# Attention scores of a graph layer: plain float32 matmuls in the two row halves of the array, in place of split float32r matmuls over both heads

## The chip, the cores and the metric

The kernel runs on one core of a Trainium2 chip. A core has five engines that run their own instruction streams and wait for each other by semaphores: PE (TensorE, the 128 x 128 matmul array), ACT (ScalarE), DVE (VectorE), POOL (GpSimd) and SP (SyncE, which here only issues DMAs). The metric is the device time of one execution in microseconds (us), the median of several runs.

## The reference

The inputs are 128 graphs with 128 tokens of 384 channels each, and a 0/1 adjacency of 128 x 128 for each graph. Six heads of 64 channels attend within a graph, along its edges; then come a projection, the residual and a layernorm without scale. All in float32:

```python
q = _heads(seq_inputs @ Wq + bq)
k = _heads(seq_inputs @ Wk + bk)
v = _heads(seq_inputs @ Wv + bv)
scores = jnp.einsum('bhqd,bhkd->bhqk', q, k) / np.sqrt(HEAD_SIZE)
bias = jnp.where(graph_mask, 0.0, NEG)[:, None]
probs = jax.nn.softmax(scores + bias, axis=-1)
ctx = jnp.einsum('bhqk,bhkd->bhqd', probs, v)
ctx = ctx.transpose(0, 2, 1, 3).reshape(seq_inputs.shape[0], seq_inputs.shape[1], H)
return ctx @ Wf + bf
...
x = _layernorm(x + _L0_gnn_ref(x, ...), axis=-1)
```

## The kernel before

**Split products.** Most matmuls run in float32r, a faster and coarser float32 format. To keep the precision, each operand is kept as two float32r parts: hi is the value cast, lo is the value minus hi. The helper `product` (L464 to L466) then issues three matmuls for one: hi times hi, lo times hi, hi times lo, all into one PSUM tile. ACT makes the hi parts, straight out of PSUM, and DVE the lo parts (L379 and L385 for q and k, L413 for the transposed probabilities, L437 for the context, L448 for x transposed, L454 for v). The transposes are matmuls in plain float32 against an identity (L489, L537). One more place is in plain float32: three matmuls at the start (L555) that project the bias of v.

**Slots.** One slot works on several graphs at different stages, so that every engine has work. The function `slot` of each engine gives its order within a slot, and `slots` runs it for the slots -5 to 129; slots 4 to 119 stand in a loop whose body is four slots. Nothing reorders the instructions of an engine. PE's order in slot n is:

1. scores of graph n, into sc_ps;
2. the six transposes of the probabilities of graph n-1, into pc_ps;
3. two of three chunks of q or k for the next pair of graphs, into a_ps and b_ps (nine products each);
4. context of graph n-1, into pc_ps;
5. the third chunk of q or k, into c_ps;
6. x of graph n+4 transposed, into a_ps; values of graph n+1, into b_ps;
7. projection of graph n-1, into o_ps.

q and k are made for two graphs at a time, over two slots: the chunks are q, k, q in one slot and k, q, k in the next (`QK_CHUNKS`). A chunk has 128 channels, so two heads: one on the partitions 0 to 63, one on 64 to 127.

**Scores, before.** k_hi and k_lo have room for 2 x 128 columns a graph and chunk. The rows of the first head stand in the first 128 columns, those of the second head in the other 128, and the rest is zero, set once by DVE at the start (L347). One matmul with q as the stationary operand (128 rows, both heads) and this moving operand of 256 columns then gives the scores of both heads. A slot takes three pairs of heads by three matmuls. PE tells DVE twice: `scores_done[0]` after two pairs, `scores_done[1]` after the third. DVE then adds the mask and takes the row maximum (`masked_max`, L368), ACT takes the exponentials in three parts, two heads each (`exps`, L286), DVE the reciprocal of the sums, POOL the scaled probabilities (L266).

**Who frees what.** ACT writes hi of a chunk (`qk_hi`: one instruction for q at L297, two of 64 rows for k at L302), DVE then lo (`qk_lo`). `qk_lo_done` tells PE both that a chunk can be used in the scores and that its PSUM tile is free. The projection waits for ctx_lo (L437), which DVE makes after ACT's ctx_hi (L324); the context waits for pt_lo (L413). In ACT's order the exponentials of heads 2 and 3 and the ctx_hi stand behind two chunks of q or k.

Of the kernel before, what the change touches and what calls it, by code (L numbers as in the profile page):

```python
# [15 lines left out]
F32 = mybir.dt.float32  # L16
# [6 lines left out]
HEAD = 64  # L23
# [71 lines left out]
def build(nc, x, adj, Wq, bq, Wk, bk, Wv, bv, Wf, bf, out):  # L95
    with ExitStack() as ctx:
# [29 lines left out]
        q_hi = sb("q_hi", [128, 2, CH, GROUP * TOK], F32R)  # L126
        q_lo = sb("q_lo", [128, 2, CH, GROUP * TOK], F32R)
# [34 lines left out]
        keys_zeroed = sem("keys_zeroed")  # L162
# [9 lines left out]
        scores_done = [sem(f"scores_done{i}") for i in range(2)]  # L172
# [6 lines left out]
        qk_hi_done = [sem(f"qk_hi_done{c}") for c in range(CH)]  # L179
# [4 lines left out]
        qk_lo_done = [sem(f"qk_lo_done{c}") for c in range(CH)]  # L184
# [86 lines left out]
        def _(act):  # L271
# [20 lines left out]
            def qk_hi(s, i):  # L292
                par, (w, c) = s.parity(2), QK_CHUNKS[s.j % 2][i]
                src = qk_ps[i][:, 0:GROUP * TOK]
                act.wait_ge(qk_done[i], s.at(3))
                if w == "q":
                    nc.scalar.activation(q_hi[:, par, c, :], src, ACT.Identity,  # L297
                                         bias=b_col["q"][:, c:c + 1]).then_inc(qk_hi_done[i], 1)
                else:
                    for h in range(2):  # L300
                        rows = slice(HEAD * h, HEAD * (h + 1))
                        last = nc.scalar.activation(  # L302
                            k_hi[rows, par, c, :, h * TOK:(h + 1) * TOK],
                            src[rows, :].rearrange("p (g t) -> p g t", g=GROUP), ACT.Identity,
                            bias=b_col["k"][rows, c:c + 1])
                    last.then_inc(qk_hi_done[i], 1)

            def slot(s):
# [6 lines left out]
                if s.qk():  # L315
                    qk_hi(s, 0)
                    qk_hi(s, 1)
# [10 lines left out]
                if s.qk():  # L328
                    qk_hi(s, 2)
# [11 lines left out]
        def _(dve):  # L341
            pc3 = pc_ps[:, 0:CH * 256].rearrange("p (c n) -> p c n", c=CH)
            k_zero = [t[rows, :, :, :, cols] for t in (k_hi, k_lo)
                      for rows, cols in ((slice(0, 64), slice(TOK, 2 * TOK)), (slice(64, 128), slice(0, TOK)))]
            for t in k_zero:
                for par in range(2):
                    last = nc.vector.memset(t[:, par].rearrange("p c g k -> p (c g) k").bitcast(F32), 0.0)  # L347
            last.then_inc(keys_zeroed, 1)
# [24 lines left out]

            def qk_lo(s, i):
                par, (w, c) = s.parity(2), QK_CHUNKS[s.j % 2][i]
                src = qk_ps[i][:, 0:GROUP * TOK]
                dve.wait_ge(qk_hi_done[i], s.at(3))
                if w == "q":
                    nc.vector.scalar_tensor_tensor(out=q_lo[:, par, c, :], in0=src, scalar=b_col["q"][:, c:c + 1],  # L379
                                                   in1=q_hi[:, par, c, :].bitcast(F32), op0=ALU.add,  # L380
                                                   op1=ALU.subtract).then_inc(qk_lo_done[i], 1)
                else:
                    for h in range(2):
# [7 lines left out]
            def slot(s):  # L391
# [27 lines left out]
                if s.qk():  # L419
                    qk_lo(s, 0)  # L420
# [182 lines left out]
```

## Time and profile before

| what | value |
|---|---|
| time, median of 3 runs | 1294.43 us (1294.23 to 1296.54) |
| span of the profiled execution | 1292.6 us, 1.8 us less than the median |
| PE (matmul) busy | 1254.1 us, 9222 instructions |
| PEld (weight load) busy | 1208.3 us, 9222 instructions |
| DVE busy | 1076.8 us |
| ACT busy | 913.9 us |
| POOL busy | 457.0 us |
| DMA | 43 GB/s over the span |

PE and PEld are two sides of one engine: each matmul has a load of its stationary operand, which can run beside the matmul ahead of it. The end of a matmul's row is modelled and rows overlap, so what a matmul costs is the distance from its start to the next start. In rows, `out<-moving,stationary` names the tiles.

### The profile page before, as it was taken

The numbers are of one execution on the slowest core, as the hardware profiler recorded it, in microseconds if no ns is written. First come the engines' busy times: TensorE is split into PE (matmuls) and PEld (weight loads), VectorE is DVE, ScalarE is ACT, GpSimd is POOL, SyncE is SP. The second block draws the span as 40 slices with busy tenths as digits, with TensorE's granted clock in tenths as the row PEclk, the third lists the DMA queues.
The fourth block names the chain that finished last, engine by engine and source line by source line (L and its number), as shares of the span: only waits on it lengthen the run. The fifth ranks groups of instructions, "written<-read, shape, count | busy, mean of one in ns | idle before, by whom it ended". The sixth has DMA issues, their size and how long they took to land.

```text
span 1292.6 us, 29893 instructions
## 1 busy us (share of the span) xinstructions
PE 1254.1 (97%) x9222; PEld 1208.3 (93%) x9222; DVE 1076.8 (83%) x3539; ACT 913.9 (71%) x2885; POOL 457.0 (35%) x647
## 2 busy tenths in 40 slices
PE   4999999999999999999999999999999999999995
PEld 3999999999999999999999999999999999999994
DVE  5788888888888888888888888888888888888885
ACT  3777677677677777777767767767767777776773
POOL 1233333333333333333333333333333333333332
PEclk9999999999999999999999999999999999999998
DMA  4011111111111111111111111111111111111100
GB/s 125 21 39 46 44 38 42 47 38 38 51 38 38 51 38 38 51 38 38 50 39 38 46 43 38 44 45 38 42 47 38 38 51 38 38 47 42 39 26 25
DMA packets 58258, 55.24 MB, mean 43 GB/s; under 512 B 23808, under 2 KB 58240, under 8 KB 58240
## 3 DMA queue, kind: packets, MB, share of 16 engines
q1 hardware_dynamic: 58240, 55.01, 14.2%
q8 instruction: 9, 0.15, 0.1%
q14 instruction: 9, 0.07, 0.0%
HBM read 29.82 MB, written 25.17 MB: 43 GB/s over the span
## 4 chain that ended last, share of the span: by engine, by line
PE 77%; ACT 14%; DVE 7%; issue 1%; DMA 1%; SPq 0%; POOL 0%; POOLq 0%; ACTq 0%; DVEq 0%
PE o_ps L464 8%; PE pc_ps L489 6%; PE b_ps L466 6%; PE b_ps L465 6%; PE b_ps L464 6%; DVE ctx_lo L437 6%; PE o_ps L466 5%; PE o_ps L465 5%; ACT ctx_hi L324 5%; ACT k_hi L302 5%; ACT probs L286 4%; PE a_ps L464 4%; PE sc_ps L465 4%; PE a_ps L466 4%; PE sc_ps L466 4%; PE sc_ps L464 4%
## 5 line engine op out<-in xcount | busy, mean ns | idle before, releaser
L312 ACT CAST pt_hi<-pc_ps 128x512 fp32r<-128x512 f32 (+1 forms) x256 | 110.1, 483 | 308.9 <-PE pc_ps L489 308.9
L286 ACT ACTIVATE probs<-neg_scores,neg_max 128x128 f32<-128x128 f32 x768 | 302.4, 396 | 7.6 <-DVE neg_max L368 1.0
L266 POOL TENSOR_TENSOR probs<-probs,prob_inv 128x768 f32<-128x768 f32 x128 | 188.4, 1472 | 322.2 <-DVE prob_inv L442 322.2
L368 DVE CUSTOM_DVE_ANT_0 neg_scores<-sc_ps,edge_bias 128x128 f32<-128x128 f32 x768 | 172.5, 287 | 17.0 <-PE sc_ps L466 15.0
L244 POOL TENSOR_TENSOR x_bf<-x_in,out_bias 128x384 f32<-128x384 f32 x128 | 128.7, 1006 | 143.2 <-DVE resid L398 125.7
L437 DVE TENSOR_TENSOR ctx_lo<-pc_ps,ctx_hi 64x384 fp32r<-64x384 f32 x256 | 141.7, 553 | 26.6 <-ACT ctx_hi L324 24.9
L464 PE MATMUL o_ps<-wf_hi,ctx_hi 128*128 128x384 f32 x384 | 143.6, 374 | 9.1 <-DVE ctx_lo L437 5.2
L257 POOL TENSOR_SCALAR var_eps<-mean_var 128x1 f32<-128x1 f32 x128 | 28.4, 222 | 345.2 <-DVE mean_var L424 345.2
L286 ACT ACTIVATION_READ_ACCUMULATOR probs<-neg_scores,neg_max 128x1 f32 x768 | 145.2, 189 | 0.0
L464 PE MATMUL b_ps<-wv_hi,xt_hi 128*128 128x384 f32 x384 | 140.9, 367 | 0.7 <-DVE k_lo L385 0.7
L413 DVE TENSOR_TENSOR pt_lo<-pc_ps,pt_hi 128x512 fp32r<-128x512 f32 (+1 forms) x256 | 130.9, 553 | 0.5 <-ACT pt_hi L312 0.5
L466 PE MATMUL o_ps<-wf_lo,ctx_hi 128*128 128x384 f32 x384 | 130.3, 339 | 0.0
L465 PE MATMUL o_ps<-wf_hi,ctx_lo 128*128 128x384 f32 x384 | 130.0, 339 | 0.0
L465 PE MATMUL b_ps<-wv_hi,xt_lo 128*128 128x384 f32 x384 | 130.0, 338 | 0.0
L466 PE MATMUL b_ps<-wv_lo,xt_hi 128*128 128x384 f32 x384 | 129.6, 338 | 0.0
L324 ACT CAST ctx_hi<-pc_ps 64x384 fp32r<-64x384 f32 x256 | 120.3, 470 | 5.6 <-PE pc_ps L466 3.4
L464 PEld LDWEIGHTS o_ps<-wf_hi,ctx_hi 128*128 128x128 f32 x384 | 72.4, 189 | 49.6 <-DVE ctx_lo L437 49.6
L464 PE MATMUL pc_ps<-pt_hi,v_hi 128*128 128x256 f32 x384 | 106.6, 278 | 4.7 <-DVE pt_lo L413 4.7
L465 PE MATMUL sc_ps<-k_hi,q_lo 128*128 128x256 f32 x384 | 108.4, 282 | 0.0
L466 PE MATMUL sc_ps<-k_lo,q_hi 128*128 128x256 f32 x384 | 108.3, 282 | 0.0
L464 PE MATMUL sc_ps<-k_hi,q_hi 128*128 128x256 f32 x384 | 108.1, 281 | 0.0
L465 PE MATMUL pc_ps<-pt_hi,v_lo 128*128 128x256 f32 x384 | 107.0, 279 | 0.0
(101 smaller groups left out, 4103.9 us busy)
## 6 DMA issues: line engine op xcount, KB each, us to landing
x_in<-in_x_dram SPq DMA_DIRECT2D x128, 192.0 KB, 2.4
out_dram<-normed SPq DMA_DIRECT2D x128, 192.0 KB, 1.9
adj_in<-in_adj_dram SPq DMA_DIRECT2D x128, 16.0 KB, 2.0
stage_q<-in_L_gnn_Wq_dram SPq DMA_DIRECT2D x1, 576.0 KB, 4.0
stage_k<-in_L_gnn_Wk_dram SPq DMA_DIRECT2D x1, 576.0 KB, 5.1
stage_v<-in_L_gnn_Wv_dram SPq DMA_DIRECT2D x1, 576.0 KB, 6.3
stage_f<-in_L_gnn_Wf_dram SPq DMA_DIRECT2D x1, 576.0 KB, 7.3
bf_row<-in_L_gnn_bf_dram SPq DMA_DIRECT2D x1, 192.0 KB, 7.2
```

The costliest lines, as they stand in the source:

```text
L244: nc.gpsimd.tensor_tensor(x_bf[:, jb, :], x_in[:, jb, :], out_bias[:], ALU.add).then_inc(x_bf_done, 1)
L266: nc.gpsimd.tensor_tensor(p, p, r, ALU.mult).then_inc(probs_done, 1)
L286: last = nc.scalar.activation(probs[:, s.half(0), cols], neg_scores[:, cols], ACT.Exp, scale=-1.0, bias=neg_max[:, s.half(0), h:h + 1], ac ...
L312: nc.scalar.copy(pt_hi[:, cols], pc_ps[:, cols]).then_inc(pt_hi_done[part], 1)
L324: last = nc.scalar.copy(ctx_hi[rows], pc3[rows, :, h * TOK:(h + 1) * TOK])
L368: last = nc.vector.tensor_tensor_reduce(out=neg_scores[:, cols], in0=sc_ps[:, cols], in1=edge_bias[:, s.half(0), :], scale=-1.0, scalar=FL ...
L413: nc.vector.tensor_tensor(pt_lo[:, cols], pc_ps[:, cols], pt_hi[:, cols].bitcast(F32), ALU.subtract).then_inc(pt_lo_done[part], 1)
L437: last = nc.vector.tensor_tensor(ctx_lo[rows], pc3[rows, :, h * TOK:(h + 1) * TOK], ctx_hi[rows].bitcast(F32), ALU.subtract)
L464: nc.tensor.matmul(out_ps, s_hi, m_hi, start=(i == 0), stop=False)
L465: nc.tensor.matmul(out_ps, s_lo, m_hi, start=False, stop=False)
L466: last = nc.tensor.matmul(out_ps, s_hi, m_lo, start=False, stop=(i == len(pairs) - 1))
L489: last = nc.tensor.transpose(pc_ps[:, cols], probs[:, s.half(1), cols], ident[:])
```

## The change

The scores are computed by six plain float32 matmuls a slot, one a head. The stationary operand is the 64 rows of q of that head, the moving one the 64 rows of its k: the heads on partitions 0 to 63 use the upper half of the array's rows, those on 64 to 127 the lower half (the built program marks them as tiles of 64 x 128 at row 0 and at row 64). Even heads write to the first PSUM bank of sc_ps, odd heads to the second. q and k are stored once, as float32 (`q_full`, `k_full`), by one ACT instruction a chunk. The lo parts, the zeroing and the wide layout of k are gone, and `qk_made`, which ACT signals, stands where `qk_lo_done` stood. There is one `scores_done` for all six heads.

```diff
-        k_hi = sb("k_hi", [128, 2, CH, GROUP, 2 * TOK], F32R)
-        k_lo = sb("k_lo", [128, 2, CH, GROUP, 2 * TOK], F32R)
+        q_full = sb("q_full", [128, 2, CH, GROUP * TOK])
+        k_full = sb("k_full", [128, 2, CH, GROUP * TOK])
...
-                if w == "q":
-                    nc.scalar.activation(q_hi[:, par, c, :], src, ACT.Identity,
-                                         bias=b_col["q"][:, c:c + 1]).then_inc(qk_hi_done[i], 1)
-                else:
-                    for h in range(2):
-                        rows = slice(HEAD * h, HEAD * (h + 1))
-                        last = nc.scalar.activation(
-                            k_hi[rows, par, c, :, h * TOK:(h + 1) * TOK],
-                            src[rows, :].rearrange("p (g t) -> p g t", g=GROUP), ACT.Identity,
-                            bias=b_col["k"][rows, c:c + 1])
-                    last.then_inc(qk_hi_done[i], 1)
+                full = q_full if w == "q" else k_full
+                nc.scalar.activation(full[:, par, c, :], src, ACT.Identity,
+                                     bias=b_col[w][:, c:c + 1]).then_inc(qk_made[i], 1)
...
+                    here = slice(h % 2 * 512 + p * TOK, h % 2 * 512 + (p + 1) * TOK)
                     last = nc.vector.tensor_tensor_reduce(
-                        out=neg_scores[:, cols], in0=sc_ps[:, cols], in1=edge_bias[:, s.half(0), :], scale=-1.0,
+                        out=neg_scores[:, cols], in0=sc_ps[:, here], in1=edge_bias[:, s.half(0), :], scale=-1.0,
...
-                    dve.wait_ge(scores_done[0], s.at(1))
-                    masked_max(s, 0)
-                    masked_max(s, 1)
-                    long_met(dve, s, keys_zeroed, 1)
-                    dve.wait_ge(scores_done[1], s.at(1))
-                    masked_max(s, 2)
+                    dve.wait_ge(scores_done, s.at(1))
+                    for p in range(CH):
+                        masked_max(s, p)
...
-                pe.wait_ge(qk_lo_done[CH - 1], s.at(2 if s.j % 2 == 0 else 1))
+                pe.wait_ge(qk_made[CH - 1], s.at(2 if s.j % 2 == 0 else 1))
                 if s.after(1):
                     pe.wait_ge(masked[CH - 1], s.at(0))
                 for p in range(CH):
-                    last = product(sc_ps[:, p * 256:(p + 1) * 256],
-                                   [(q_hi[:, par, p, here], q_lo[:, par, p, here],
-                                     k_hi[:, par, p, s.half(0), :], k_lo[:, par, p, s.half(0), :])])
-                    if p >= 1:
-                        last.then_inc(scores_done[p - 1], 1)
+                    for half in range(2):
+                        rows = slice(HEAD * half, HEAD * (half + 1))
+                        last = nc.tensor.matmul(sc_ps[:, half * 512 + p * TOK:half * 512 + (p + 1) * TOK],
+                                                q_full[rows, par, p, here], k_full[rows, par, p, here],
+                                                start=True, stop=True)
+                last.then_inc(scores_done, 1)
```

On PE, in the loop, between the projection of one slot and the first chunk of q or k, these instructions stood (line, operation, out<-moving,stationary, size of the output, semaphores waited for):

```order
L464 MATMUL sc_ps<-k_hi,q_hi 128x256 [waits masked2,qk_lo_done2]
L465 MATMUL sc_ps<-k_hi,q_lo 128x256
L466 MATMUL sc_ps<-k_lo,q_hi 128x256
L464 MATMUL sc_ps<-k_hi,q_hi 128x256
L465 MATMUL sc_ps<-k_hi,q_lo 128x256
L466 MATMUL sc_ps<-k_lo,q_hi 128x256
L464 MATMUL sc_ps<-k_hi,q_hi 128x256
L465 MATMUL sc_ps<-k_hi,q_lo 128x256
L466 MATMUL sc_ps<-k_lo,q_hi 128x256
L489 MATMUL pc_ps<-ident,probs 128x128 [waits ctx_lo_done,probs_done]
L489 MATMUL pc_ps<-ident,probs 128x128 x5
```

Now the same place reads:

```order
L420 MATMUL o_ps<-wf_lo,ctx_hi 128x384
L435 MATMUL sc_ps<-k_full,q_full 128x128 [waits masked2,qk_made2]
L435 MATMUL sc_ps<-k_full,q_full 128x128 x5
L446 MATMUL pc_ps<-ident,probs 128x128 [waits ctx_lo_done,probs_done]
L446 MATMUL pc_ps<-ident,probs 128x128 x5
L456 REGISTER_ALU
L420 MATMUL a_ps<-xt_hi,wk_hi 128x256 [waits xt_lo_done]
```

Nine matmuls with 256 columns became six with 128, and the neighbours are the same. On DVE, in a slot with the chunks k, q, k, what stood between the row statistics and the transposed x was:

```order
L418 BN_STATS stats<-resid 128x6 [waits resid_done]
L385 SCALAR_TENSOR_TENSOR k_lo<-a_ps,bk_col,k_hi 64x2x128 [waits qk_hi_done0]
L385 SCALAR_TENSOR_TENSOR k_lo<-a_ps,bk_col,k_hi 64x2x128
L424 BN_AGGR mean_var<-stats 128x2 [waits stats_done,keys_zeroed]
L379 SCALAR_TENSOR_TENSOR q_lo<-b_ps,bq_col,q_hi 128x256 [waits qk_hi_done1]
L431 TENSOR_SCALAR normed<-resid,mean_var,rstd 128x384 [waits stored1,rstd_done]
L437 TENSOR_TENSOR ctx_lo<-pc_ps,ctx_hi 64x384 [waits ctx_hi_done]
L437 TENSOR_TENSOR ctx_lo<-pc_ps,ctx_hi 64x384
L442 RECIPROCAL prob_inv<-prob_sum 128x6 [waits exp_done]
L385 SCALAR_TENSOR_TENSOR k_lo<-c_ps,bk_col,k_hi 64x2x128 [waits qk_hi_done2]
L385 SCALAR_TENSOR_TENSOR k_lo<-c_ps,bk_col,k_hi 64x2x128
```

Now it is:

```order
L380 BN_STATS stats<-resid 128x6 [waits resid_done]
L384 BN_AGGR mean_var<-stats 128x2 [waits stats_done,ident_made]
L389 TENSOR_SCALAR normed<-resid,mean_var,rstd 128x384 [waits stored1,rstd_done]
L395 TENSOR_TENSOR ctx_lo<-pc_ps,ctx_hi 64x384 [waits ctx_hi_done]
L395 TENSOR_TENSOR ctx_lo<-pc_ps,ctx_hi 64x384
L400 RECIPROCAL prob_inv<-prob_sum 128x6 [waits exp_done]
```

All lo parts of q and k are gone, so ctx_lo stands directly behind normed's wait for rstd. On ACT, in the same slot, the stretch from the first chunk to ctx_hi was:

```order
L302 ACTIVATE k_hi<-a_ps,bk_col 64x2x128 [waits qk_done0]
L302 ACTIVATE k_hi<-a_ps,bk_col 64x2x128
L297 ACTIVATE q_hi<-b_ps,bq_col 128x256 [waits qk_done1]
L286 ACTIVATE probs,prob_sum<-neg_scores,neg_max 128x128 [waits masked1]
L286 ACTIVATE probs,prob_sum<-neg_scores,neg_max 128x128
L324 CAST ctx_hi<-pc_ps 64x384 [waits ctx_done]
```

Now it is:

```order
L292 ACTIVATE k_full<-a_ps,bk_col 128x256 [waits qk_done0]
L292 ACTIVATE q_full<-b_ps,bq_col 128x256 [waits qk_done1]
L281 ACTIVATE probs,prob_sum<-neg_scores,neg_max 128x128 [waits masked1]
L281 ACTIVATE probs,prob_sum<-neg_scores,neg_max 128x128
L311 CAST ctx_hi<-pc_ps 64x384 [waits ctx_done]
```

A chunk of k is one instruction instead of two, and the rest of the order stands.

## Rows read from the trace of the kernel before

**Rows 1.** The page's head: span, and busy time and instructions of each engine.

```profile
span 1292.6 us, 29893 instructions
PE 1254.1 (97%) x9222; PEld 1208.3 (93%) x9222; DVE 1076.8 (83%) x3539; ACT 913.9 (71%) x2885; POOL 457.0 (35%) x647
```

**Rows 2.** Timeline of PE, scores: start, duration (us), engine, line, operation, tiles, form.

```profile
607.49 0.34 PE L466 MATMUL o_ps<-wf_lo,ctx_hi 128*128 128x384 f32 x1
607.66 0.28 PE L464 MATMUL sc_ps<-k_hi,q_hi 128*128 128x256 f32 x1
...
608.62 0.28 PE L466 MATMUL sc_ps<-k_lo,q_hi 128*128 128x256 f32 x1
608.74 0.82 PE L489 MATMUL pc_ps<-ident,probs 128*128 128x128 f32 x6
609.31 0.36 PE L464 MATMUL a_ps<-xt_hi,wk_hi 128*128 128x256 f32 x1
```

**Rows 3.** View of waits, PE, 60 to 1200 us: total us, times, longest.

```profile
PEld o_ps L464 <- DVE ctx_lo L437: 41.3, 117, 0.4
```

**Rows 4.** Timeline of PE, end of the values and start of the projection, two slots.

```profile
605.42 0.34 PE L465 MATMUL b_ps<-wv_hi,xt_lo 128*128 128x384 f32 x1
605.60 0.34 PE L466 MATMUL b_ps<-wv_lo,xt_hi 128*128 128x384 f32 x1
606.00 0.45 PE L464 MATMUL o_ps<-wf_hi,ctx_hi 128*128 128x384 f32 x1
606.28 0.33 PE L465 MATMUL o_ps<-wf_hi,ctx_lo 128*128 128x384 f32 x1
...
615.36 0.34 PE L466 MATMUL b_ps<-wv_lo,xt_hi 128*128 128x384 f32 x1
...
615.98 0.34 PE L465 MATMUL o_ps<-wf_hi,ctx_lo 128*128 128x384 f32 x1
```

**Rows 5.** Timeline of PE and PEld at the start: plain float32, then split products.

```profile
13.50 4.18 PE L555 MATMUL o_ps<-stage_f,bv_rows 128*128 128x384 f32 x6 [13.50 <-DVE bv_rows L356]
14.27 0.34 PEld L555 LDWEIGHTS o_ps<-stage_f,bv_rows 128*128 128x128 f32 x1 [0.30 <-issue]
14.91 0.34 PEld L555 LDWEIGHTS o_ps<-stage_f,bv_rows 128*128 128x128 f32 x1 [0.30 <-issue]
23.48 0.42 PE L465 MATMUL a_ps<-xt_hi,wq_lo 128*128 128x256 f32 x1
23.70 0.41 PE L466 MATMUL a_ps<-xt_lo,wq_hi 128*128 128x256 f32 x1
```

**Rows 6.** Groups by line, shapes apart: count, busy us, mean ns, idle before.

```profile
L379 DVE SCALAR_TENSOR_TENSOR q_lo<-a_ps,bq_col,q_hi 128x256 fp32r<-128x256 f32 x64 | 31.0, 484 | 6.5 <-ACT q_hi L297 3.4
```

**Rows 7.** Timeline of one slot: ACT, POOL and DVE up to ctx_lo.

```profile
601.96 0.95 ACT L302 ACTIVATE k_hi<-b_ps,bk_col 64x256 fp32r<-64x256 f32 x2 [0.22 <-PE b_ps L466]
602.81 0.57 POOL L260 TENSOR_TENSOR rstd<-var_eps,minus_half 128x1 f32<-128x1 f32 x1
602.94 0.98 DVE L385 SCALAR_TENSOR_TENSOR k_lo<-b_ps,bk_col,k_hi 64x256 fp32r<-64x256 f32 x2 [0.60 <-ACT k_hi L302]
...
603.83 0.96 ACT L324 CAST ctx_hi<-pc_ps 64x384 fp32r<-64x384 f32 x2
604.82 1.12 DVE L437 TENSOR_TENSOR ctx_lo<-pc_ps,ctx_hi 64x384 fp32r<-64x384 f32 x2 [0.38 <-ACT ctx_hi L324]
```

**Rows 8.** Timeline of PE: the context's last product in that slot.

```profile
602.68 0.28 PE L466 MATMUL pc_ps<-pt_lo,v_hi 128*128 128x256 f32 x1
```

**Rows 9.** Timeline of PE and DVE: second pair of scores, first mask, pt_lo.

```profile
608.26 0.28 PE L466 MATMUL sc_ps<-k_lo,q_hi 128*128 128x256 f32 x1
...
608.72 0.29 DVE L368 CUSTOM_DVE_ANT_0 neg_scores<-sc_ps,edge_bias 128x128 f32<-128x128 f32 x1 [0.24 <-PE sc_ps L466]
...
609.99 1.02 DVE L413 TENSOR_TENSOR pt_lo<-pc_ps,pt_hi 128x512 fp32r<-128x512 f32 x2
```

**Rows 10.** Timeline of DVE at the start: the wait for the biases.

```profile
11.96 0.17 DVE L352 TENSOR_SCALAR bq_col<-bq_col 128x3 f32<-128x3 f32 x1 [3.60 <-DMA bf_row<-in_L_gnn_bf_dram]
```

More of the change, by code:

```diff
@@ L170, in build @@
         stored = [sem(f"stored{j}") for j in range(2)]
-        scores_done = [sem(f"scores_done{i}") for i in range(2)]
+        scores_done = sem("scores_done")
         pt_done = [sem(f"pt_done{i}") for i in range(2)]
@@ L178, in build @@
         pt_hi_done = [sem(f"pt_hi_done{i}") for i in range(2)]
-        qk_hi_done = [sem(f"qk_hi_done{c}") for c in range(CH)]
+        qk_made = [sem(f"qk_made{c}") for c in range(CH)]
         ctx_hi_done, xt_hi_done, v_hi_done = sem("ctx_hi_done"), sem("xt_hi_done"), sem("v_hi_done")
@@ L183, in build @@
         pt_lo_done = [sem(f"pt_lo_done{i}") for i in range(2)]
-        qk_lo_done = [sem(f"qk_lo_done{c}") for c in range(CH)]
         ctx_lo_done, xt_lo_done, v_lo_done = sem("ctx_lo_done"), sem("xt_lo_done"), sem("v_lo_done")
@@ L290, in exps, with qk_biased @@
                     last.then_inc(exp_done, 1)
-            def qk_hi(s, i):
+            def qk_biased(s, i):
                 par, (w, c) = s.parity(2), QK_CHUNKS[s.j % 2][i]
@@ L315, in slot @@
                 if s.qk():
-                    qk_hi(s, 0)
-                    qk_hi(s, 1)
+                    qk_biased(s, 0)
+                    qk_biased(s, 1)
                 if s.has(0):
@@ L328, in slot @@
                 if s.qk():
-                    qk_hi(s, 2)
+                    qk_biased(s, 2)
                 if s.has(4):
@@ L342, in _ @@
             pc3 = pc_ps[:, 0:CH * 256].rearrange("p (c n) -> p c n", c=CH)
[L343 to L348, printed above, removed]
             dve.wait_ge(w_loaded["q"], 16)
@@ L372, in masked_max @@
                 last.then_inc(masked[p], 1)
[L374 to L383, printed above, removed]
-                        rows, cols = slice(HEAD * h, HEAD * (h + 1)), slice(h * TOK, (h + 1) * TOK)
-                        last = nc.vector.scalar_tensor_tensor(
-                            out=k_lo[rows, par, c, :, cols], in0=src[rows, :].rearrange("p (g t) -> p g t", g=GROUP),
-                            scalar=b_col["k"][rows, c:c + 1], in1=k_hi[rows, par, c, :, cols].bitcast(F32),
-                            op0=ALU.add, op1=ALU.subtract)
-                    last.then_inc(qk_lo_done[i], 1)
             def slot(s):
@@ L442, in slot @@
                     nc.vector.reciprocal(prob_inv[:, s.half(0), :], prob_sum[:, s.half(0), :]).then_inc(inv_done, 1)
-                if s.qk():
-                    qk_lo(s, 2)
                 if s.has(4):
@@ L500, in qk_products @@
                     else:
-                        pe.wait_ge(qk_lo_done[0], s.at(2))
+                        pe.wait_ge(qk_made[0], s.at(2))
                 elif i == 1 and s.after(0):
@@ L504, in qk_products @@
                 elif s.after(-1):
-                    pe.wait_ge(qk_lo_done[i], s.at(2))
+                    pe.wait_ge(qk_made[i], s.at(2))
                 product(qk_ps[i][:, 0:GROUP * TOK],
@@ L531, in transposed_x @@
                 if s.qk():
-                    pe.wait_ge(qk_lo_done[0], s.at(3))
+                    pe.wait_ge(qk_made[0], s.at(3))
                 elif s.after(-3):
@@ L543, in values @@
                 if s.qk():
-                    pe.wait_ge(qk_lo_done[1], s.at(3))
+                    pe.wait_ge(qk_made[1], s.at(3))
                 else:
@@ L550, in _ @@
             pe.wait_ge(ident_made, 1)
-            pe.wait_ge(keys_zeroed, 1)
             pe.wait_ge(bv_repeated, CH)
```

11 lines of the change are left out of this document (2 added, 9 removed).

## The prediction

> **What bounds the kernel now.** I read the page's head first: PE is busy for 1254.1 of 1292.6 us [rows 1], but its rows overlap, so busy time says little of how much room is left. The timeline of one slot says more, because the distance from one matmul's start to the next is what it costs. In the scores nine products start between 607.66 and 608.74, 0.12 us each, and the six transposes behind them between 608.74 and 609.31 [rows 2]. Nothing is missing there: PE goes from product to product at the pace of the array. Then I asked the view of waits for the stretch from 60 to 1200 us, 117 slots. It has a single line for PE: the weight load of the projection waits for ctx_lo, 41.3 us in 117 times [rows 3]. So PE is the bound, with one stall a slot, and a term counts only if it is PE's own time or that stall.
>
> What the stall costs is read from the timeline [rows 4]. Products of 384 columns start 0.17 to 0.18 us apart when nothing is missing (605.42 to 605.60; 607.49 to 607.66 in [rows 2]). At 605.60 the last product of the values starts; the projection's first two should follow at 605.78 and 605.95 and start at 606.00 and 606.28: 0.33 us lost. In the next slot 615.36 should lead to 615.71 and leads to 615.98: 0.27. I take 0.30, for 127 slots: 38 us. (The second of the two suffers because the load that it needs was not hidden behind a running product; that is 0.10 of the loss.)
>
> **The change part by part.**
>
> *Removed from PE:* nine products of 256 columns, 608.74 - 607.66 = 1.07 us a slot with rounding [rows 2], 128 times: 137 us.
>
> *Added to PE:* six plain float32 products of 128 columns, on 64 rows of the array each. The kernel has plain float32 products in one place, at the start, and they show the price [rows 5]. Three in the code are six rows in the trace: each plain product is done twice, with a load each time. The loads of 384 columns stand at 14.27 and 14.91, 0.64 us apart, 1.67 ns a column. The split products run at the same early pace at 23.48 and 23.70: 0.22 for 256 columns, 0.84 ns a column. So a plain product takes two rows of twice the time a column, four times the array time. A row of 128 columns then costs as much as a split one of 256. The transposes, float32 with 128 columns, agree: 0.82 us for six of 0.27 to 0.28, so (0.82 - 0.28) / 5 = 0.108 apart [rows 2]. I take 0.109. The slot's scores are 12 such rows:
>
> - one behind the other: 12 x 0.109 = 1.31 us, 0.24 more than now;
> - the two halves together: products start in order, and one half's two rows follow each other, so the second half's first row can start beside the first half's second. In this staircase each pair of heads adds 0.22, and the 12 rows are through after 7 x 0.109 + 0.02 = 0.78 us. For that the loads must overlap too: 12 at the 0.108 spacing of the transposes, each of which has its own load, would again be 1.30.
>
> No row of before uses half of the array, so 0.78 and 1.31 are the two bounds. I take the overlap: the two heads stand on different partitions and different PSUM banks (columns 0 and 512 of sc_ps), so nothing that they name is shared.
>
> *Going from whole to half rows and back,* twice a slot, is not in the trace either. From below it is 0: transposes follow split products, and split products of other widths follow them, at the plain spacing [rows 2]. From above, PE would have to empty and load anew each time: a score row lasts 0.28 while the next starts after 0.12, so 0.16 to empty, plus 0.11 for an exposed load, 0.27 a crossing, 0.54 a slot. Near rows speak for little, but they are all whole-array rows; I take 0.08 a crossing, 0.16 a slot.
>
> The Trainium skill has a rule against the change: TensorEngine Tiling (Array Packing), section Key Properties, says that changing the tiling mode drains the engine. No run so far shows such a change of mode. By that rule, priced with the 0.16 of the score row, the scores would cost 0.78 + 0.32 = 1.10 and the time would be 1260, the upper end of the forecast's own range below. The same section says that different tiles load and multiply in parallel, which is the staircase above.
>
> *Moved and removed on ScalarE and VectorE:* k was written as two instructions of 64 rows (0.95 us for both) and is now one, so ScalarE has 0.47 us less a chunk of k; VectorE loses the lo parts, 0.48 for a chunk of q and 0.98 for one of k [rows 6, 7]; a slot has three chunks, one or two of them k. Neither engine bounds, but they end the projection's wait. In the slot shown [rows 7]: ScalarE writes k_hi from 601.96 to 602.91, then two exponentials, then ctx_hi from 603.83; VectorE makes ctx_lo from 604.82 for 1.12. After the change ctx_hi comes 0.47 earlier, at 603.36 (the context's last product is over at 602.68 + 0.28 = 602.96 [rows 8], so it can). VectorE, without k_lo, does normed as soon as rstd is there, 602.81 + 0.57 = 603.38, to 603.9, and ctx_lo from about 604.35 to 605.5. PE wants it at 605.78, so the stall goes, with 0.25 to spare. In a slot with two chunks of k, ScalarE gains less, as q then waits for PE's b_ps, but VectorE loses two k_lo ahead of ctx_lo; by the same steps it has 0.4 to spare. So all 38 us come off.
>
> *What is late next:* the masks now wait for all scores, not for two pairs. Before, the first mask started at 608.72, 0.18 behind the end of the second pair's record (608.54), and pt_lo ended 2.29 us later, 611.01 [rows 9]. After, the first mask starts 0.27 + 0.18 behind the start of the last score row, about 0.34 behind the first transpose, and pt_lo ends 2.63 behind that. Context comes 0.57 + 18 x 0.12 = 2.73 behind it. That is 0.1 to spare; missed by 0.1, it would cost 0.1 and an exposed load, 0.2 a slot, 26 us. A crossing behind the scores delays the transposes and so gives room.
>
> *At no cost or gain:* VectorE's zeroing of k at the start is gone, but its next wait, for the DMA of the biases, ended 3.60 us after its last work, at 11.96, and ends there whatever stands ahead of it [rows 10]; ScalarE's casts get some slack only. No DMA is added or moved; the adjacency, x and output queues wait for the same events. Filling and draining the pipeline may change by 2 us.
>
> **The sum.** With S for the slot's scores and crossings: 1292.6 - 137 - 38 + 128 S = 1117.6 + 128 S in the profiled span. The median of the runs is 1294.4, 1.8 above the span (launch and end), so the time is 1119.4 + 128 S. With S = 0.78 + 0.16 = 0.94: **1240 us**.
>
> **The rivals.**
>
> 1. *The halves overlap, but more is lost at their edges* (S of 1.11 to 1.32, or the context's wait of 0.2 in place of the projection's). For it: each crossing exposes a load, as the projection's second row shows for a wait, and pt_lo has only 0.1 to spare. Against: with both, one covers the other. 1261 to 1288.
> 2. *The halves don't overlap: the change doesn't do what it says.* Either the rows or the loads go one at a time; loads stand no closer than the transposes' 0.108 in the rows here. S of 1.31 to 1.40; the 38 us from the stall pay for it: 1287 to 1298.
> 3. *No overlap, and crossings that cost* (the slower side). Same as 2 with over 0.05 a crossing, and 0.16 to 0.27 by the row's tail: S of 1.40 to 1.85, 1298 to 1356. It decides from S = 1.37 upwards, where the scores have eaten all of the stall's 38 us.
> 4. *Cheaper than 0.78:* the half rows or loads are shorter than whole ones. Nothing in the trace speaks for it. Below 1215.
>
> **How the numbers follow.** My forecast, overlap with crossings of 0 to 0.33 a slot (1219 to 1261), has 0.46; rival 1 0.13, rival 2 0.17, rival 3 0.17, rival 4 0.07. The bound of no change is 0.2%, 2.6 us, about what timing this kernel can tell. Faster: 0.46 + 0.13 + 0.07 and half of rival 2, 0.74; within it 0.06, a third of rival 2; slower 0.20. A range of 1215 to 1310 leaves out rival 4 and the upper two thirds of rival 3, 0.18. The forecast's own range is 1219 to 1261.
>
> **What would show it.** Twelve score rows a slot whose starts come in near pairs (a few ns and about 0.1 us apart) and span about 0.7 us say that the halves overlap; an even 0.11 says they don't. The distance from the projection's last row to the first score row, and from the last score row to the first transpose, shows the crossings: 0.17 and 0.11 if free. The line of the projection waiting for ctx_lo should be gone from the view of waits, and none for pt_lo in its place. VectorE should fall by some 280 us of busy time (192 chunks of q at 0.48, 192 of k at 0.98), ScalarE by some 90 (192 at 0.47). The prediction is wrong if the rows are priced otherwise on half of the array, or if a new line stands among PE's waits.

## The result, and the profile after

The changed kernel takes 1254.08 us (median of 4 runs, 1252.97 to 1254.57), against 1294.61 us of the kernel before in the same measurement: a ratio of 0.968, with an interval of 0.967 to 0.970. It is faster by 40.5 us. The forecast was 1240, with a range of 1215 to 1310; the time lies inside the forecast's own range of 1219 to 1261, near the end at which the crossings cost the most.

The head of the page after answers to [rows 1]:

```profile
span 1252.4 us, 29768 instructions
PE 1220.3 (97%) x9606; PEld 1167.2 (93%) x9606; DVE 825.8 (66%) x2955; ACT 809.8 (65%) x2693; POOL 456.3 (36%) x647
```

PE has 384 instructions more: 12 rows a slot where nine stood, 128 times. It remains the bound. The chain that ended last is PE nearly throughout; before, a fifth of it went through ScalarE and VectorE (first line before, second after):

```profile
PE 77%; ACT 14%; DVE 7%; issue 1%; DMA 1%; SPq 0%; POOL 0%; POOLq 0%; ACTq 0%; DVEq 0%
...
PE 97%; DVE 1%; DMA 1%; ACT 0%; SPq 0%; issue 0%; POOLq 0%; ACTq 0%; POOL 0%; DVEq 0%
```

The timeline of PE over the scores answers to [rows 2]:

```profile
606.33 0.34 PE L422 MATMUL o_ps<-wf_lo,ctx_hi 128*128 128x384 f32 x1
606.60 0.94 PE L435 MATMUL sc_ps<-k_full,q_full 64*128 64x128 f32 x12
607.47 0.88 PE L446 MATMUL pc_ps<-ident,probs 128*128 128x128 f32 x6
608.10 0.36 PE L420 MATMUL a_ps<-xt_hi,wk_hi 128*128 128x256 f32 x1
```

Three narrow windows of the same stretch, which show the rows that run at 606.60, at 606.86 and at 607.51, tell how the twelve rows lie (a narrow window gives the rows that touch it, with the start of the first):

```profile
606.60 0.38 PE L435 MATMUL sc_ps<-k_full,q_full 64*128 64x128 f32 x2
...
606.60 0.49 PE L435 MATMUL sc_ps<-k_full,q_full 64*128 64x128 f32 x4
...
607.26 0.28 PE L435 MATMUL sc_ps<-k_full,q_full 64*128 64x128 f32 x2
```

Two rows start together at 606.60, and the last two together at 607.26. So the halves do overlap, six pairs of rows in place of twelve rows, and first start to last start is 0.66 us where twelve rows one behind the other would have 1.2. Whole, the passage from the projection's last row to the first chunk took 609.31 - 607.49 = 1.82 us before [rows 2] and takes 608.10 - 606.33 = 1.77 now. With nine products at 1.07 before, the new scores and their edges cost 1.02: S = 1.02, where the prediction had 0.94.

The other half of the change shows in the end of the values and the start of the projection, which answers to [rows 4]:

```profile
604.74 0.34 PE L422 MATMUL b_ps<-wv_lo,xt_hi 128*128 128x384 f32 x1
604.91 0.34 PE L420 MATMUL o_ps<-wf_hi,ctx_hi 128*128 128x384 f32 x1
605.09 0.34 PE L421 MATMUL o_ps<-wf_hi,ctx_lo 128*128 128x384 f32 x1
```

The three starts are 0.17 and 0.18 apart: the plain spacing, so the stall of 0.30 a slot is gone. In the view of waits (60 to 1160 us, total us, times, longest) PE has no line, and its weight load has one, which answers to [rows 3]; two of DVE's lines stand below it:

```profile
PEld sc_ps L435 <- issue: 29.6, 117, 0.3
...
DVE neg_scores L350 <- PE sc_ps L435: 48.7, 117, 0.5
DVE ctx_lo L395 <- ACT ctx_hi L311: 36.0, 117, 0.5
```

No engine is waited for by PE any more. The line that is left, "issue", names no releaser: the weight load of the first half row stands idle for 0.25 us in every slot at the place where half rows begin. That it is the crossing, and not the semaphores which that row waits for, is tested below. DVE now waits for the scores and for ScalarE.

### The profile page after: what moved, and what is told of

It reads as the page before. It is cut to its first block, busy times and chain, and to the rows that moved or that the text cites. A ratio compares the mean times of both kernels' runs of the same rounds, so it can differ in the third digit from the quotient of the medians.

```text
span 1252.4 us, 29768 instructions
## 1 busy us (share of the span) xinstructions
PE 1220.3 (97%) x9606; PEld 1167.2 (93%) x9606; DVE 825.8 (66%) x2955; ACT 809.8 (65%) x2693; POOL 456.3 (36%) x647
## 4 chain that ended last, share of the span: by engine, by line
PE 97%; DVE 1%; DMA 1%; ACT 0%; SPq 0%; issue 0%; POOLq 0%; ACTq 0%; POOL 0%; DVEq 0%
PE b_ps L421 9%; PE b_ps L420 9%; PE b_ps L422 9%; PE sc_ps L435 9%; PE pc_ps L446 8%; PE o_ps L420 6%; PE o_ps L421 5%; PE o_ps L422 5%; PE a_ps L420 4%; PE a_ps L422 4%; PE c_ps L422 4%; PE c_ps L420 4%; PE pc_ps L420 4%; PE pc_ps L422 4%; PE a_ps L421 4%; PE c_ps L421 4%
## 5 line engine op out<-in xcount | busy, mean ns | idle before, releaser
L389 DVE TENSOR_SCALAR normed<-resid,mean_var,rstd 128x384 f32<-128x384 f32 x128 | 61.4, 480 | 138.2 <-POOL rstd L255 138.2
L420 PE MATMUL o_ps<-wf_hi,ctx_hi 128*128 128x384 f32 x384 | 131.2, 342 | 4.4 <-DVE ctx_lo L395 4.4
L435 PEld LDWEIGHTS sc_ps<-k_full,q_full 64*128 64x128 f32 x1536 | 95.7, 187 | 32.4 <-issue 32.4
L363 DVE TENSOR_TENSOR resid<-o_ps,x_bf 128x384 f32<-128x384 f32 x128 | 71.4, 557 | 77.5 <-PE o_ps L422 77.5
L435 PE MATMUL sc_ps<-k_full,q_full 64*128 64x128 f32 x1536 | 120.2, 289 | 0.0
L404 DVE TENSOR_TENSOR xt_lo<-a_ps,xt_hi 128x384 fp32r<-128x384 f32 x128 | 71.4, 558 | 67.7 <-ACT xt_hi L319 67.7
L446 PE MATMUL pc_ps<-ident,probs 128*128 128x128 f32 x768 | 112.8, 283 | 0.0
```

What stands on the lines that cost most here:

```text
L420: nc.tensor.matmul(out_ps, s_hi, m_hi, start=(i == 0), stop=False)
L435: last = nc.tensor.matmul(sc_ps[:, half * 512 + p * TOK:half * 512 + (p + 1) * TOK], q_full[rows, par, p, here], k_full[rows, par, p, here ...
L446: last = nc.tensor.transpose(pc_ps[:, cols], probs[:, s.half(1), cols], ident[:])
```

## The experiments

The times below are medians, and the ratios are to the kernel before on the same chip (1295.4 to 1296.0 us there). Two questions: what do the twelve rows cost and why 1.02, and which part of the change took the stall away?

**Splitting the scores from the relief of ScalarE and VectorE.** This kernel keeps the nine split products of the kernel before, and takes the work off the two other engines: no lo parts on DVE, one ACT instruction a chunk of k. It leaves out the lo parts and half of the rows of k, so its scores aren't the reference's; the instructions on PE are those of the kernel before.

```diff
-                    for h in range(2):
+                    for h in range(1):
                         rows = slice(HEAD * h, HEAD * (h + 1))
...
-                if s.qk():
-                    qk_lo(s, 0)
```

> The kernel before with its nine split score products, and both engines relieved as in the change: no lo parts of q and k on VectorE, and one ScalarE instruction a chunk of k (64 rows; the other 64 rows of k stay zero, and so do the lo parts: both are left out of the computation). Theory A (the gain of the change is the projection's stall, and the scores on half rows with their crossings take nearly what the split ones took, 1.02 us against 1.07): the stall goes entirely, 38 us off, 1256 to 1262. Theory B (the scores' own time is most of the gain, and the run with VectorE alone relieved had all that the relief can give): 1277 as there.

It took 1256.85 us (1256.63 to 1257.62), ratio 0.970 (0.969 to 0.972). With the scores in their old form, the kernel is nearly as fast as with the whole change (0.968). Its page's head:

```profile
span 1255.8 us, 29123 instructions
PE 1222.9 (97%) x9222; PEld 1217.7 (97%) x9222; DVE 834.9 (66%) x2961; ACT 809.6 (64%) x2693; POOL 457.2 (36%) x647
```

DVE and ACT stand where the change has them, PE's count where the kernel before has it. The projection follows the values without a gap:

```profile
607.26 0.34 PE L462 MATMUL b_ps<-wv_lo,xt_hi 128*128 128x384 f32 x1
607.43 0.34 PE L460 MATMUL o_ps<-wf_hi,ctx_hi 128*128 128x384 f32 x1
607.61 0.34 PE L461 MATMUL o_ps<-wf_hi,ctx_lo 128*128 128x384 f32 x1
```

The relief is worth 1295.4 - 1256.9 = 38.5 us, the 38 of the prediction. For the new form of the scores 0.0019 of 1295 is left, 2 to 3 us, about as much as the two intervals leave open. The traces say a little more: from scores to scores a slot takes 9.46 us here and 9.42 in the change (means of 100 slots), 0.04 less, which is 5 us in 128 slots.

**Which of the two engines.** First VectorE alone: the kernel before without the lo parts of q and k (they stay zero), ScalarE as it was (k in two instructions).

```diff
-                if s.qk():
-                    qk_lo(s, 0)
```

> The kernel before with its nine split score products, but VectorE doesn't compute the lo parts of q and k (they stay zero; that part of the computation is left out), and PE waits for the hi parts in their place. ScalarE still writes k_hi by two instructions. Theory A (the gain of the change is the projection's stall, and the stall has two makers: ScalarE's late ctx_hi in slots with one chunk of k, VectorE's late ctx_lo in slots with two): the stall goes in the slots with two chunks of k only, 64 x 0.27 = 17 us off, near 1277. Theory A2 (VectorE alone makes the stall): all 38 us off, near 1256. Theory B (the gain comes from cheaper scores): 1294, unchanged.

1278.59 us (1277.3 to 1279.64), ratio 0.986 (0.985 to 0.988). The wait is left in half of the slots (60 to 1130 us):

```profile
PEld o_ps L460 <- DVE ctx_lo L435: 21.3, 56, 0.4
```

Then the same from the other side: the change with k by two ACT instructions of 64 rows.

```diff
-                nc.scalar.activation(full[:, par, c, :], src, ACT.Identity,
-                                     bias=b_col[w][:, c:c + 1]).then_inc(qk_made[i], 1)
+                parts = (slice(0, 128),) if w == "q" else (slice(0, HEAD), slice(HEAD, 128))
+                for rows in parts:
+                    last = nc.scalar.activation(full[rows, par, c, :], src[rows, :], ACT.Identity,
+                                                bias=b_col[w][rows, c:c + 1])
+                last.then_inc(qk_made[i], 1)
```

> The changed kernel, but ScalarE writes a chunk of k by two instructions of 64 rows again; VectorE stays relieved. Theory A (two makers of the stall): in slots with one chunk of k, ctx_hi is as late as before, and 0.33 us of stall returns there, 64 x 0.33 = 21 us, near 1275; in slots with two chunks none. Theory A2 (VectorE alone made the stall): 1254. Theory B (the gain is the scores' own time): 1254.

1274.67 us (1273.87 to 1276.9), ratio 0.984 (0.982 to 0.985), and again half of the slots:

```profile
PEld o_ps L423 <- DVE ctx_lo L398: 20.8, 55, 0.4
```

The two agree: with VectorE relieved and ScalarE not, half of the stall comes off, whatever the form of the scores. It is left in the slots with one chunk of k. Last ScalarE alone: the change with instructions of the shape of the lo parts on DVE, at their places. They read weights and write a tile that nobody reads.

```diff
+            def busy(s, i):
+                w, c = QK_CHUNKS[s.j % 2][i]
+                dve.wait_ge(qk_made[i], s.at(3))
...
+                if s.qk():
+                    busy(s, 0)
```

> The changed kernel, with VectorE kept as busy as before: at the places of the lo parts of q and k it runs instructions of the same kind and size on weights, into a tile that nobody reads. By the steps of the prediction ScalarE's shorter chunk of k brings ctx_hi forward, and VectorE with its old load still reaches ctx_lo in time. Theory A (ScalarE's relief alone ends the stall): 1254 to 1258. Rival (VectorE's relief is what ended it): the stall of 0.3 a slot returns, near 1290. Theory B (the scores' own time is the gain): 1254.

1289.49 us (1287.91 to 1290.28), ratio 0.995 (0.993 to 0.996): the time that the rival gave, and not by the rival's wait. The projection's line is gone; in its place PE has these (60 to 1130 us):

```profile
PE pc_ps L440 <- issue: 14.9, 55, 0.3
...
PEld pc_ps L440 <- DVE pt_lo L389: 24.3, 55, 0.5
```

The context waits for pt_lo in half of the slots. Against the change that is 1289.5 - 1254.1 = 35 us over some 64 slots, 0.55 each; the lines show 24.3 / 55 + 14.9 / 55 = 0.71, of which the wait of the load and the idle time of the array behind it may overlap. But this wait doesn't show what the lo parts would cost, because the stand-ins were not always as short as they. The slot ahead of each wait has two chunks of k, and there the pair for the third chunk (DVE, L366) ran like this:

```profile
612.34 0.34 PE L442 MATMUL b_ps<-wv_lo,xt_hi 128*128 128x384 f32 x1
...
612.51 0.37 PE L440 MATMUL o_ps<-wf_hi,ctx_hi 128*128 128x384 f32 x1
612.52 2.05 DVE L366 SCALAR_TENSOR_TENSOR spare<-stage_k,bk_col,stage_v 64x256 f32<-64x256 f32 x2
...
612.68 1.61 POOL L262 TENSOR_TENSOR probs<-probs,prob_inv 128x768 f32<-128x768 f32 x1 [1.85 <-DVE prob_inv L418]
...
614.22 0.94 PE L455 MATMUL sc_ps<-k_full,q_full 64*128 64x128 f32 x12
...
615.99 0.28 DVE L351 CUSTOM_DVE_ANT_0 neg_scores<-sc_ps,edge_bias 128x128 f32<-128x128 f32 x1
```

In the kernel before, the lo parts at the same place, also beside POOL's scaling of the probabilities (its trace has that at 615.94 for 1.47 us), took less than half of it:

```profile
615.90 0.98 DVE L385 SCALAR_TENSOR_TENSOR k_lo<-c_ps,bk_col,k_hi 64x256 fp32r<-64x256 f32 x2
```

The pair is 2.05 - 0.98 = 1.07 us too long. VectorE then runs without a gap up to the masks, which start 615.99 - 614.22 = 1.77 us behind the first score row; in the other slots, and in the change, it is 1.12. So the masks, and pt_lo behind them, are 0.65 late, less than the pair's excess. An estimate from these rows: with stand-ins as short as the lo parts the context wouldn't wait, and the time would be near the change's. No run shows it.

What this run does show is the projection. In the slots with two chunks of k the context isn't late, VectorE is as busy as before up to ctx_lo, and the projection follows the values 612.51 - 612.34 = 0.17 behind, the plain spacing (its second product is 0.03 late). In those slots either relief is enough. In the slots with one chunk of k ScalarE's is needed (the two runs above); whether it is enough there stays open, as the late context also gives ctx_lo more time.

**What a crossing costs.** The change with one whole-array product more, weights by weights, split format, 128 columns, into columns of sc_ps that nobody reads: once between the first and the second pair of heads (`p == 1`), once, as a control, ahead of the first pair (`p == 0`).

```diff
                 for p in range(CH):
+                    if p == 1:
+                        nc.tensor.matmul(sc_ps[:, 384:512], w_hi["q"][:, 0, 0:128], w_hi["k"][:, 0, 0:128],
+                                         start=True, stop=True)
```

> The changed kernel with one product more: a whole-array split-format matmul of 128 columns (weights times weights, into columns of sc_ps that nobody reads) between the first and the second pair of heads. Theory A (going from whole to half rows and back costs about 0.35 us a slot, as the gaps of 0.27 ahead of the scores and 0.20 behind them suggest): the product's own 0.06 to 0.11 and two crossings more, 0.35, together 52 to 59 us more, 1306 to 1313. Rival (the gaps come from the semaphore waits of the first score and of the first transpose, not from the change of rows): the product's own time alone, 8 to 14 us, 1262 to 1268.

> The control to the run with the product between the pairs: the same extra product ahead of the first pair, so that the number of crossings stays two a slot. It now carries the semaphore waits of the scores, and the first half row follows it without any. Both theories: the product's own time, 8 to 14 us more, 1262 to 1268. By theory A the gap ahead of the first half row stays; by the rival it goes.

Between the pairs: 1313.18 us (1312.03 to 1314.15), ratio 1.013 (1.012 to 1.015). Ahead of them: 1260.72 us (1260.12 to 1262.7), ratio 0.973 (0.972 to 0.975). The same product at the same count costs 52.5 us more where it cuts the half rows in two: 0.41 us a slot for one crossing out and one back. The timeline of the first:

```profile
604.29 0.34 PE L422 MATMUL o_ps<-wf_lo,ctx_hi 128*128 128x384 f32 x1
604.56 0.49 PE L438 MATMUL sc_ps<-k_full,q_full 64*128 64x128 f32 x4
604.98 0.33 PE L434 MATMUL sc_ps<-wk_hi,wq_hi 128*128 128x128 f32 x1
605.24 0.72 PE L438 MATMUL sc_ps<-k_full,q_full 64*128 64x128 f32 x8
605.88 0.88 PE L449 MATMUL pc_ps<-ident,probs 128*128 128x128 f32 x6
```

The product starts at 604.98 and the next half rows 0.26 behind it, where 128 columns of this format need about 0.06 (an estimate: half of the 0.12 of 256 columns [rows 2]; the control's 1260.72 - 1254.08 over 128 slots gives 0.05). The timeline of the control, with the product ahead of the first pair:

```profile
609.62 0.34 PE L422 MATMUL o_ps<-wf_lo,ctx_hi 128*128 128x384 f32 x1
609.79 0.22 PE L434 MATMUL sc_ps<-wk_hi,wq_hi 128*128 128x128 f32 x1
609.95 0.94 PE L438 MATMUL sc_ps<-k_full,q_full 64*128 64x128 f32 x12
```

There the semaphores that the scores wait for stand ahead of the whole-array product, and it starts 0.17 behind the projection's last row, as any product does. So those waits cost nothing; the gap has moved to the first half row, 0.16 behind the product instead of 0.06. Nor is it the change from the split format to plain float32: before, whole-array transposes followed split products at 608.74 - 608.62 = 0.12, the plain spacing [rows 2]. The gap of 0.09 to 0.10 belongs to the change of mode. The Trainium skill, TensorEngine Tiling (Array Packing), section Key Properties, says that changing the tiling mode drains the engine and that different tiles run in parallel; the trace agrees with both, the first at 0.41 us for two crossings, the second by rows that start together.

**How far PE looks ahead.** If rows of one half had to wait for all earlier rows, the order of the heads would decide the overlap. The change with three even heads and then three odd ones:

```diff
-                for p in range(CH):
-                    for half in range(2):
+                for half in range(2):
+                    for p in range(CH):
```

> The six score matmuls in another order: the three even heads (upper half of the array's rows), then the three odd heads (lower half). In the changed kernel's trace a score row of one half starts 0.007 us behind one of the other half, and pairs of rows stand 0.11 apart, so the two halves run together. Theory A (rows start strictly in the order of the program, so the halves overlap only because the heads alternate): 12 rows one behind the other, about 6 x 0.11 = 0.67 us a slot more, near 1340 us. Theory B (PE looks ahead and each half takes its next row as soon as that half is free, whatever stands between): the order doesn't matter, 1254 us within 4.

1297.36 us (1293.71 to 1300.56), ratio 1.0016 (1.0005 to 1.0027): neither of the two. The timeline shows why; behind the whole block stand two narrow windows, at 608.14 and at 608.18:

```profile
607.84 1.26 PE L435 MATMUL sc_ps<-k_full,q_full 64*128 64x128 f32 x12
609.03 0.44 PE L446 MATMUL pc_ps<-ident,probs 128*128 128x128 f32 x2
...
607.84 0.49 PE L435 MATMUL sc_ps<-k_full,q_full 64*128 64x128 f32 x2
...
607.84 0.70 PE L435 MATMUL sc_ps<-k_full,q_full 64*128 64x128 f32 x4
```

The block takes 609.03 - 607.84 = 1.19 us where the change has 607.47 - 606.60 = 0.87; the 0.32 in 128 slots are 41 us of the 43. At 608.14 only two rows have started, at 608.18 four. One half's rows stand 0.11 apart, so the two at 608.14 are even and one of the two new ones is of the odd half: it starts 0.33 behind the block, beside the third even row and ahead of the three even rows that precede it in the program. PE looked past three waiting rows, but with five waiting, at 607.84, and with four, at 608.14, it didn't. An order of two even, two odd, one even, one odd puts four even rows ahead of the first odd one:

```diff
-                for p in range(CH):
-                    for half in range(2):
+                for p, half in ((0, 0), (1, 0), (0, 1), (1, 1), (2, 0), (2, 1)):
```

> The changed kernel with the heads in the order even, even, odd, odd, even, odd. In the run with all even heads first, the odd half's first load started 0.33 us behind the first row, when three of the even half's six rows had started and three stood ahead of it. Theory (PE starts a row of the other half past about three rows that still wait, no further): the odd half starts one row later than in the changed kernel, 0.11 us a slot, and the even half has its last two rows beside the odd half's, so 14 us more, near 1268. Rival (the program's order alone decides): two rows later, about 0.22 a slot, near 1282. If the order doesn't matter: 1254.

1254.16 us (1253.91 to 1254.85), ratio 0.968 (0.967 to 0.970): no change, and the expectation failed. In a window at 607.44 two rows start together from the first:

```profile
607.43 0.39 PE L435 MATMUL sc_ps<-k_full,q_full 64*128 64x128 f32 x2
```

It was the working of the expectation that failed: once the first even row has started, only three wait ahead of the first odd one, and three were looked past in the run before. Both runs fit a look-ahead past three waiting rows and not past four; whether it is the loads or the products that count stays open.

**Paying a crossing less per row of work.** A block of half rows pays its way in and out once, however many rows it has, so the transposes behind the scores were put on half rows too: 12 of 64 x 64 instead of 6 of 128 x 128, one half to each PSUM bank, which pt_hi and pt_lo read bank by bank. The wait for the probabilities was moved ahead of the last score matmul, so that it doesn't stand between the two blocks.

```diff
-                    last = nc.tensor.transpose(pc_ps[:, cols], probs[:, s.half(1), cols], ident[:])
+                    for half in range(2):
+                        rows = slice(HEAD * half, HEAD * (half + 1))
+                        last = nc.tensor.transpose(pc_ps[:, half * 512 + h * HEAD:half * 512 + (h + 1) * HEAD],
+                                                   probs[rows, s.half(1), cols], ident[rows, rows])
```

> A version: the transposes of the probabilities, which stand right behind the scores, go to the row halves as well, 64 rows each, 12 of 64 columns in place of 6 of 128, one half into each PSUM bank; ScalarE and VectorE read them by bank. No crossing is added: the way back to whole rows moves behind the transposes. If the halves overlap as in the scores and a transpose of 64 columns takes half the time of one of 128, six pairs take 0.33 us in place of 0.57: 0.25 a slot, 32 us, near 1222; the margin of pt_lo before the context is then used up, which may give back up to 0.2 a slot, so 1222 to 1248. If the loads set the pace at 0.11 a pair, no gain: 1254.

1240.81 us (1238.74 to 1241.12), ratio 0.957 (0.955 to 0.959). In the timeline the way from the first score row to the first transpose goes from 0.87 us (606.60 to 607.47 in the change) to 0.77, since there is no crossing between them now, and the transposes go from 0.63 us (607.47 to 608.10) to 0.47, the way back to whole rows included. What lies further down is new:

```profile
600.42 0.94 PE L443 MATMUL sc_ps<-k_full,q_full 64*128 64x128 f32 x12
601.19 0.53 PE L461 MATMUL pc_ps<-ident,probs 64*128 64x64 f32 x12
601.66 0.39 PE L426 MATMUL a_ps<-xt_hi,wk_hi 128*128 128x256 f32 x1
...
603.78 0.28 PE L428 MATMUL b_ps<-xt_lo,wq_hi 128*128 128x256 f32 x1
603.93 0.35 PE L426 MATMUL pc_ps<-pt_hi,v_hi 128*128 128x256 f32 x1
604.13 0.28 PE L427 MATMUL pc_ps<-pt_hi,v_lo 128*128 128x256 f32 x1
```

The context's first two products stand 0.15 and 0.20 behind the rows ahead of them, where 0.12 is plain: 0.11 a slot lost. No line of the view of waits shows it: by the rows' modelled ends PE has no idle time there. The context comes earlier now, and pt_lo, behind all the masks on VectorE, had only 0.1 to spare by the prediction. So the mask of heads 4 and 5, which nobody needs that early, was put behind pt_lo, on top of the half-row transposes:

```diff
-                    for p in range(CH):
-                        masked_max(s, p)
+                    masked_max(s, 0)
+                    masked_max(s, 1)
                 if s.has(-1):
...
+                if s.has(0):
+                    masked_max(s, 2)
```

> The version with the transposes in row halves, and the mask of heads 4 and 5 behind pt_lo as well. In that version's trace the first product of the context starts 0.160 us behind the last of b_ps and the second 0.194 behind the first, where 0.118 and 0.114 are usual: 0.12 us a slot lost, which I take for a wait for pt_lo. If so, 15 us come off, near 1226. If the context waits for something else there, 1241.

1223.62 us (1221.9 to 1224.41), ratio 0.944 (0.943 to 0.946), and the plain 0.12 is back:

```profile
605.41 0.28 PE L430 MATMUL b_ps<-xt_lo,wk_hi 128*128 128x256 f32 x1
605.53 0.29 PE L428 MATMUL pc_ps<-pt_hi,v_hi 128*128 128x256 f32 x1
605.65 0.28 PE L429 MATMUL pc_ps<-pt_hi,v_lo 128*128 128x256 f32 x1
```

The moved mask in the change alone is the control:

> The changed kernel with VectorE's mask of heads 4 and 5 behind pt_lo instead of ahead of it: pt_lo ends 0.42 us earlier, and the third part of the exponentials may begin later. In the changed kernel nothing on PE waits for pt_lo in the view of waits, so nothing is to be gained: 1254 within 4. If there is a hidden wait of the context for pt_lo, a few us less.

1254.61 us (1253.46 to 1255.83), ratio 0.969 (0.967 to 0.971): no difference, so in the change itself pt_lo is in time. The version with both edits is 5.6% faster than the kernel before and 2.4% faster than the change.

## Why the prediction was right, and by how much

- **PE is the bound, with one stall: right.** The chain after is PE for 97%, and no engine is left that PE waits for.
- **The halves overlap: right,** shown by the rows that start together. The staircase was wrong in its shape, and with it the premise that products start in order. The two heads don't start half a head apart but at once, so the twelve rows are six pairs. That alone would be cheaper than the 0.78: six pairs at 0.11 are 0.67. But one load lies open: in the narrow windows above the second pair ends at 606.60 + 0.49 = 607.09 and so, with a row's 0.28, starts at 606.81, 0.21 behind the first. 0.10 is lost there, and the sum is 0.77. That it comes out at the prediction's 0.78 is luck: two errors that cancel.
- **The crossings, 0.16: mis-sized.** S came out at 1.02, so 0.24 for the two edges beside the 0.78, or 0.35 with the exposed load of the second pair. Entering: 606.60 - 606.33 = 0.27 in place of 0.17. Leaving: 607.47 - 607.26 = 0.21 in place of 0.11, and the six transposes take 0.63 (608.10 - 607.47) in place of 0.57 (609.31 - 608.74 [rows 2]). The extra pair of crossings measured by itself costs 0.41, within the 0 to 0.54 that the prediction kept. This term, 0.08 x 128 = 10 us, is most of the 14 us by which the forecast was too fast.
- **The stall, 38 us: right,** and nearly the whole gain: the relief of the two engines alone gives 38.5. The prediction's sum had it beside 17 us for the scores (1.07 - 0.94, 128 times); the timeline leaves (1.07 - 1.02) x 128 = 6 for them, and the comparison with the old scores some 3 to 5. Of what is left over between 1119.4 + 128 x 1.02 = 1250 and 1254, 4 us, the traces place some 3. From scores to scores a slot takes 9.75 us before and 9.46 with both engines relieved, so the stall was 0.287 a slot, 36.7 us in 128 slots; and the first chunk and the context take 0.011 longer in the change, 1.4 us.
- **ScalarE and VectorE: right in the result, open in part.** The steps to ctx_lo had both reliefs in them. In the slots with one chunk of k ScalarE's is needed: with VectorE's alone the projection's wait stays. In the slots with two chunks, where the prediction counted on VectorE's loss of two k_lo, VectorE's is enough, but so is ScalarE's. That the change needs both isn't shown; the run that kept VectorE busy lost its 35 us to stand-ins that ran longer than the lo parts.
- **What is late next, pt_lo with 0.1 to spare: right, and decisive for what came later.** It holds in the change, breaks when the masks are 0.65 late, and breaks when the transposes get shorter.
- **The busy times.** The rows of the lo parts were 279 us in the groups and are gone, as predicted (280); the page's figure for VectorE fell by 251. The page counts time in which two rows overlap once: the durations of VectorE's rows add up to 1251 us before and 969 after, 282 less. ScalarE's row durations fell by 89 (1092 to 1003), where 90 were predicted, and its figure on the page by 104.
- **The rivals.** Rows one behind the other (2 and 3) fall by the pairs. Rival 1 had the right mechanism, edges that cost more, and began at S = 1.11; the 1.02 lies between it and the forecast. Rival 4 falls by the time, though the pairs themselves are cheaper than the staircase.

## What to carry to other kernels

When an edit replaces work on the bounding engine and also takes work off its helpers, measure the two apart before giving the credit to the first: here the new matmuls were worth some 3 to 6 us and the shorter way to ctx_lo 38. Two heads on the two row halves of the array do run together, if matmuls of the two halves stand near each other in the program (one and one, or two and two, but not three and three); but each passage between half and whole rows costs 0.1 to 0.2 us, so half-row work belongs together in one block, and there should be as much of it as can be had. After each shortening ask which wait has the least to spare, and reorder that engine's work first: one moved mask was worth nothing by itself and 17 us behind the shorter transposes.

## What the runs showed of the hardware that was not expected

- Rows of the two halves start together, and PE starts a row of one half ahead of earlier rows of the other: past three waiting rows, not past four. The Trainium skill, TensorE: Matmul & The Clock Gate, Part 3, says that matmuls start in program order; by the two starts between 608.14 and 608.18 in the order of even, then odd heads, this doesn't hold between row halves here, and the measurement decides.
- Two crossings between whole and half rows cost 0.41 us as an extra pair, and 0.35 a slot in the change (in both, the open load of the second pair included).
- Half-row transposes of 64 columns go through in pairs: twelve take 0.47 us from first start to the next product (601.66 - 601.19), the crossing back included, where six whole ones of 128 columns take 0.57 [rows 2], and 0.63 right behind half rows.
- A loss of 0.11 us a slot at the context gave no line in the view of waits; only the spacing of starts showed it.
- 64 of the 576 stand-ins on VectorE, which read two operands from SBUF, took 1.6 us or a little more, the others 0.43 to 0.53. All but one of the 64 started while POOL scaled the probabilities; none of the others did. The lo parts of the kernel before, with one operand from PSUM, took 0.48 to 0.49 at that place.
